# Attention in eight steps of four heads, with three regroupings ahead of it

## What was changed

Attention: a step now covers the four heads of a quad in both softmaxes. Two score products fill banks 2 and 3, one exponential of 128x1024 reads both, and 32 value products follow. Scores of step g+1 wait for the exponential of step g. The work beside the steps is laid out anew over eight steps. In the mixer, four weight splits (chunks 11 to 14) go from VectorE to GpSimd, after its products; weight chunks are fetched once the chunk two before has its high part; the identity tile has a semaphore of its own; the product with the skip sum comes at group 10. The first feed-forward's first normalisation is interleaved with the mixer's residual additions. The fills of attention's constant tiles move from behind the first feed-forward to the kernel's start (`q_blocks`, `q_stack`) and to behind the mixer's `rstd` (the others).

```diff
@@ mixer_sync @@
             for i in range(0, GROUPS // 2):
...
-                    sp.wait_ge(chunk_lo, h + 1)
+                    if h > 1:
+                        sp.wait_ge(chunk_hi, h - 1)
                     sp.dma_start(w_raw[:, bass.ds(h * WCHUNK, WCHUNK)], w_ffn0[h]).then_inc(in_raw[par], 16)
...
@@ mixer_gpsimd @@
+            attn.constants_gpsimd(pool, range(2, 7))
             pool.wait_ge(a_vt, 4)
...
+                    if h == 10:
+                        pool.wait_ge(a_skip, 1)
+                        pool.tensor_tensor(
+                            U[:].rearrange("p k b (h j) -> p (k b h) j", j=GI),
+                            CTXT[:].rearrange("p k b (h j) -> p (k b h) j", j=GI),
+                            SK[:].unsqueeze(2).to_broadcast([P, KC * NSEQ * GROUPS, GI]), ALU.mult).then_inc(a_u, 1)
...
+            for n, h in enumerate(DOWN_CHUNKS):
+                split_lo(pool, h + 1, bass.ds(h * WCHUNK, WCHUNK), down_lo)
+                if n == 1:
+                    ffn0.norm.gpsimd(pool, FIRST)
...
@@ mixer_tensor @@
-            pe.wait_ge(in_const, 16 * 6)
+            pe.wait_ge(in_ident, 16)
...
@@ mixer_vector @@
-                    split_lo(dve, h + 1, bass.ds(h * WCHUNK, WCHUNK), chunk_lo)
+                    if h not in DOWN_CHUNKS:
+                        split_lo(dve, h + 1, bass.ds(h * WCHUNK, WCHUNK), chunk_lo)
...
+                if n == 0:
+                    dve.wait_ge(a_res, 1)
+                    ffn0.norm.stats(dve, FIRST)
+                if n == 1:
+                    ffn0.norm.aggregate(dve, FIRST)
+                    ffn0.norm.variance(dve, FIRST)
+                if n == 2:
+                    ffn0.norm.scale(dve, FIRST)
...
-            PAIR_STEPS = (0, 2, 4, 5, 6, 7, 9, 10)
+            PAIRS = ((0,), (1,), (2,), (3,), (4, 5), (6, 7), (), ())
...
+            def sk_tensor(self, pe, b, par, g):
...
+                if 8 * b + g > 0:
+                    pe.wait_ge(self.skread, 8 * b + g)
+                for n, m in enumerate((mask_hi, mask_lo)):
+                    pe.matmul(ps[:, 2, :].rearrange("p (t q) -> p t q", t=4), ident_r[:],
+                              m[:, par, :].unsqueeze(1).to_broadcast([P, 4, TOK]), start=(n == 0), stop=False)
+                for a in range(2):
+                    mm = pe.matmul(ps[:, 2 + a, :], KAT[:, par, g, a, :], QB[:, g, :, :].rearrange("p t q -> p (t q)"),
+                                   start=(a == 1), stop=True)
+                mm.then_inc(self.sk, 1)
...
@@ the tensor body @@
+                    for g in range(QUADS):
+                        self.sk_tensor(pe, b, par, g)
+                        if g > 0:
+                            self.pv_tensor(pe, b, par, g - 1)
+                        elif out:
+                            self.pv_tensor(pe, b - 1, 1 - par, QUADS - 1)
+                        pairs = self.PAIRS[g] if maxima else ()
+                        for m in pairs[:1]:
+                            self.sq_tensor(pe, b + 1, 1 - par, m)
+                        if g in (0, 1) and late:
+                            self.turn_tensor(pe, b + 1, [self.FAT1 if g else self.FKT1])
+                        if g == 3 and out:
+                            self.project_out_tensor(pe, b - 1)
+                        if g == 3 and front:
+                            self.turn_x_tensor(pe, b + 2)
+                        if g == 4 and front:
+                            self.project_qk_tensor(pe, b + 2)
                             self.project_v_tensor(pe, b + 2)
+                        if g == 5 and front:
                             self.project_a_tensor(pe, b + 2)
+                        for m in pairs[1:]:
+                            self.sq_tensor(pe, b + 1, 1 - par, m)
+                        if g == 6 and maxima:
                             self.max_tensor(pe, b + 1)
+                        if g == 6 and front:
+                            self.turn_tensor(pe, b + 2, [self.FQT0, self.FQT1])
+                        if g == 7 and front:
                             self.turn_tensor(pe, b + 2, [self.FKT0, self.FAT0])
...
@@ the scalar body @@
+                    for g in range(QUADS):
+                        act.wait_ge(self.sk, 8 * b + g + 1)
+                        if 8 * b + g > 1:
+                            act.wait_ge(self.pv, 8 * b + g - 1)
+                        at = 2 * (g % 2)
+                        act.activation(PR[:, at:at + 2].rearrange("p a t q -> p (a t q)"),
+                                       ps[:, 2:4, :].rearrange("p a n -> p (a n)"), ACT.Exp).then_inc(self.skread, 1)
+                        if g == 0 and out:
+                            self.evacuate_scalar(act, b - 1)
...
+                        if g == 2 and out:
+                            self.turned_out_scalar(act, b - 1)
...
@@ the vector body @@
+                        if m == 2 and out:
+                            self.out_rest_vector(dve, b - 1)
...
                         if m == 3 and out:
-                            self.out_rest_vector(dve, b - 1)
-                        if m == 4 and out:
                             self.residual_vector(dve, b - 1)
...
         def _(pool):
+            attn.constants_gpsimd(pool, range(2))
             mixer_gpsimd(pool)
             ffn0.gpsimd(pool, attn.weights_gpsimd)
-            attn.constants_gpsimd(pool)
```

More of the change, by code:

```diff
@@ L205, in program @@
         in_x = [sem("in_x0"), sem("in_x1")]
-        in_ctx, in_const, in_late = sem("in_ctx"), sem("in_const"), sem("in_late")
+        in_ctx, in_const, in_late, in_ident = sem("in_ctx"), sem("in_const"), sem("in_late"), sem("in_ident")
         in_toep = [sem("in_toep0"), sem("in_toep1")]
         in_raw = [sem("in_raw0"), sem("in_raw1")]
-        chunk_hi, chunk_lo, later_lo = sem("chunk_hi"), sem("chunk_lo"), sem("later_lo")
+        chunk_hi, chunk_lo, down_lo, later_lo = sem("chunk_hi"), sem("chunk_lo"), sem("down_lo"), sem("later_lo")
+        DOWN_CHUNKS = range(11, 15)
         consts = sem("consts")
@@ L235, in mixer_sync @@
             sp.dma_start(X[:, 4:8, :], x[4:8].rearrange("b s c -> s b c")).then_inc(in_x[1], 16)
-            sp.dma_start(ident[:], ident_d).then_inc(in_const, 16)
+            sp.dma_start(ident[:], ident_d).then_inc(in_ident, 16)
             sp.dma_start(CTXT[:], ctx_t.rearrange("p (k b s) -> p k b s", k=KC, b=NSEQ)).then_inc(in_ctx, 16)
@@ L254, in mixer_scalar @@
         def mixer_scalar(act):
-            act.wait_ge(in_const, 16 * 6)
+            act.wait_ge(in_const, 16 * 5)
             act.activation(TG[:], G[:], ACT.Tanh).then_inc(gates_ready, 1)
@@ L322, in mixer_vector @@
             st = Steps(dve, a_steps, 0)
-            dve.sem_inc(chunk_lo, 2)
             dve.memset(mhalf[:], -0.5).then_inc(consts, 1)
@@ L341, in mixer_vector @@
                                   ALU.subtract, ALU.mult).then_inc(a_xn, 1)
-            dve.wait_ge(in_const, 16 * 6)
+            dve.wait_ge(in_ident, 16)
+            dve.wait_ge(in_const, 16 * 5)
             dve.tensor_copy(ident_r[:], ident[:]).then_inc(consts, 1)
@@ L663, in d_tensor @@
                     pe.wait_ge(self.res, 1 + b)
+                    if self.layer == 0 and b is FIRST:
+                        pe.wait_ge(down_lo, len(DOWN_CHUNKS))
                 k0, nk = TGROUPS[g]
@@ L685, in tensor @@
                 if self.layer == 0:
-                    pe.wait_ge(chunk_lo, 2 + GROUPS)
+                    pe.wait_ge(chunk_lo, GROUPS - len(DOWN_CHUNKS))
                 else:
@@ L740, in vector @@
                 dve.wait_ge(consts, 6 if self.layer == 0 else 8)
-                self.norm.vector(dve, 0, lambda: None)
+                if self.layer == 1:
+                    self.norm.vector(dve, FIRST, lambda: None)
                 self.x_vector(dve, 0)
@@ L767, in gpsimd @@
             def gpsimd(self, pool, beside=None):
-                self.norm.gpsimd(pool, 0)
+                if self.layer == 1:
+                    self.norm.gpsimd(pool, FIRST)
                 if beside:
@@ L899, in query_blocks_sync @@
                 if b is not FIRST:
-                    sp.wait_ge(self.sk, 16 * (b - 1) + 8 * (part + 1))
+                    sp.wait_ge(self.sk, 8 * (b - 1) + 4 * (part + 1))
                 self.used_up(sp, self.half_front(b), self.FQT1)
@@ L951, in weights_gpsimd, with constants_gpsimd @@
                 pool.tensor_tensor(wa_lo[:], wa_raw[:], wa_hi[:].bitcast(F32), ALU.subtract).then_inc(later_lo, 1)
-            def constants_gpsimd(self, pool):
-                for tile, value in ((QS[:], 0.0), (AS[:], 0.0), (KS[:], 0.0), (QB[:].bitcast(F32), 0.0), (VOUT[:], 0.0),
-                                    (VINN[:], 0.0), (ONES[:], 0.0)):
-                    pool.memset(tile, value).then_inc(self.setup, 1)
[L958 to L962, removed]
+            def constants_gpsimd(self, pool, which):
+                tiles = ((QB[:].bitcast(F32), 0.0), (QS[:], 0.0), (AS[:], 0.0), (KS[:], 0.0), (VOUT[:], 0.0),
```

(96 more changed lines are left out.)

## What the kernel has to compute

```python
x = x + tanh(g_xattn[0]) * long_convolution(layernorm(x), k, skip, ctx, ctx)        # the mixer
x = x + tanh(g_ffn[0])   * moe_8_experts_top2_and_shared(layernorm(x))             # first feed-forward
x = x + tanh(g_xattn[1]) * attention_32_heads(layernorm(x), mask, ctx)             # + second softmax over ctx
x = x + tanh(g_ffn[1])   * moe_64_experts_top6_capacity_128(layernorm(x))          # second feed-forward

# attention, per head of 8 channels, rotary q and k
w   = softmax(q @ k.T / sqrt(8) + mask);            out  = w @ v
w_a = tanh(gate) * softmax(q @ k_ctx.T / sqrt(8));  out += w_a @ v_ctx
```

## Baseline

| | before |
|---|---|
| median of 3 runs | 823.61 us (812.08 to 829.22) |
| the profiled execution, its time | 823.16 us |
| its span | 821.4 us, 14078 instructions |
| PE / PEld busy | 734.4 us (89%) / 577.2 us (70%) |
| DVE / ACT / POOL busy | 415.9 us (51%) / 320.5 us (39%) / 186.1 us (23%) |
| mean granted clock | 0.909 |
| chain that ended last, by engine | PE 76%, DVE 19%, ACT 1%, DMA 1% |

### One profiled run, no edit

How to read it: one execution, slowest core, us unless ns; L and a number is a source line. 1 busy time by engine, 2 the same in 40 slices (tenths; PEclk the granted TensorE clock), 3 DMA queues, 4 the chain that set the end, 5 groups by cost and what they waited for, 6 DMA issues and landing times.

```text
span 821.4 us, 14078 instructions
## 1 busy us (share of the span) xinstructions
PE 734.4 (89%) x5640; PEld 577.2 (70%) x5640; DVE 415.9 (51%) x927; ACT 320.5 (39%) x671; POOL 186.1 (23%) x234
## 2 busy tenths in 40 slices
PE   2795799999979677989899999999898699999998
PEld 2232699999979455667676676666655588888887
DVE  5999555555564243554425345253532455455453
ACT  2122344444424404362616262534444244444442
POOL 3464200000040410231303130312101122222222
PEclk9999599999989957997969696978999699999999
DMA  4353100000000000211111111010111000000000
GB/s 166 88 181 104 51 2 1 1 1 1 1 1 1 21 3 14 58 41 31 41 31 41 31 23 48 12 50 13 53 24 42 1 7 8 7 7 8 1 7 14
DMA packets 20832, 25.37 MB, mean 31 GB/s; under 512 B 2720, under 2 KB 16416, under 8 KB 20512
## 3 DMA queue, kind: packets, MB, share of 16 engines
q1 hardware_dynamic: 20768, 24.47, 10.4%
HBM read 19.75 MB, written 1.05 MB: 25 GB/s over the span
## 4 chain that ended last, share of the span: by engine, by line
PE 76%; DVE 19%; ACT 1%; DMA 1%; issue 1%; SPq 1%; POOL 0%; DVEq 0%; ACTq 0%; PEldq 0%
PE ps L83 16%; PE ps L84 14%; PE ps L85 14%; PE ps L1077 8%; PE ps L1034 5%; PE ps L1061 4%; PE ps L638 4%; PE ps L1063 4%; PE ps L1040 3%; DVE xn_then_rope L1353 3%; DVE row_max L1331 3%; DVE w_lo L230 3%; PE ps L1014 2%; DVE z L365 2%; DVE mixed_t L372 2%
## 5 line engine op out<-in xcount | busy, mean ns | idle before, releaser
L1331 DVE TENSOR_REDUCE row_max<-ps 128x4 f32<-128x512 f32 x128 | 82.1, 684 | 153.8 <-PE ps L1040 153.8
L83 PE MATMUL ps<-w_hi,xt_hi 128*128 128x352 f32 (+4 forms) x368 | 134.1, 364 | 7.6 <-DVE hidden L608 5.7
L1258 ACT ACTIVATE probs<-ps 128x512 f32<-128x512 f32 x128 | 77.0, 603 | 149.0 <-PE ps L1077 87.0
L84 PE MATMUL ps<-w_lo,xt_hi 128*128 128x352 f32 (+4 forms) x368 | 128.3, 349 | 0.0
L85 PE MATMUL ps<-w_hi,xt_lo 128*128 128x352 f32 (+4 forms) x368 | 128.1, 348 | 0.0
L597 ACT ACTIVATE silu_gate<-ps 128x176 f32<-128x176 f32 (+1 forms) x168 | 56.7, 338 | 149.3 <-PE ps L85 149.0
L83 PEld LDWEIGHTS ps<-w_hi,xt_hi 128*128 128x128 f32 x368 | 71.8, 195 | 15.1 <-DVE hidden L608 6.0
L83 PE MATMUL ps<-w_hi,hidden_t_hi 128*128 128x256 f32 (+1 forms) x272 | 82.2, 302 | 0.0
L84 PE MATMUL ps<-w_lo,hidden_t_hi 128*128 128x256 f32 (+1 forms) x272 | 76.5, 281 | 0.0
L85 PE MATMUL ps<-w_hi,hidden_t_lo 128*128 128x256 f32 (+1 forms) x272 | 76.4, 281 | 0.0
L85 PEld LDWEIGHTS ps<-w_hi,xt_lo 128*128 128x128 f32 x368 | 71.9, 195 | 6.0
(11 more groups left out here) (176 smaller groups left out, 1407.2 us busy)
## 6 DMA issues: line engine op xcount, KB each, us to landing
w_raw<-in_w_ffn SPq DMA_DIRECT2D x32, 404.0 KB, 3.2
q_blocks<-q_t SPq DMA_DIRECT2D x64, 48.0 KB
toeplitz<-in_toep SPq DMA_DIRECT2D x16, 128.0 KB, 3.1
residual<-in_x SPq DMA_DIRECT2D x2, 512.0 KB, 4.6
ctx_t<-in_ctx_t SPq DMA_DIRECT2D x1, 1024.0 KB, 6.9
wa_raw<-in_w_attn SPq DMA_DIRECT2D x1, 1024.0 KB, 4.7
q_blocks<-max_t SPq DMA_DIRECT2D x64, 8.0 KB
out<-residual SPq DMA_DIRECT2D x8, 128.0 KB, 1.7
```

What stands on the lines that cost most here:

```text
L83: pe.matmul(out, hi, w_hi, start=first, stop=False)
L84: pe.matmul(out, hi, w_lo, start=False, stop=False)
L1258: act.activation(PR[:, k % 4, :, :].rearrange("p t q -> p (t q)"), ps[:, 2 + k % 2, :], ACT.Exp).then_inc(self.skread, 1)
L1331: dve.tensor_reduce(MX[:, r, part, :, at:at + 2].rearrange("p w j -> p j w"), ps[:, k % 2, :].rearrange("p (j w s) -> p j w s", j=2, w=2), ...
```

## A guess before measuring

The prediction took attention bodies to be bound by TensorE and its granted clock. It summed 30 + 3 + 6 + 1 = 40 us, less 3 us, to a 37 us gain: 786 us, range 760 to 814 us.

## On the chip

New time over old: 0.9556, so faster.

The changed kernel takes 781.55 us (median of 4 runs, 778.51 to 784.48) beside 826.41 us for the kernel before in the same comparison: a ratio of 0.9556, 95% interval 0.9425 to 0.9687. It is faster. The ratio leaves out two of the four runs before (829.22 and 829.31 us), which were over 1.5% slower than the fastest; so it stands for 817.85 to 781.55 us, a gain of 36.3 us. The profiled execution took 784.48 us.

A forecast was written before the change was run, and what follows sets the result against it.

The forecast's parts named there:

- Half of the clock loss comes back, 3.9 us a body: Attention bodies: half-clock running cost TensorE 8.7 and 6.7 us in two bodies; half returns, 3.9 us a body.
- Most of TensorE's wait for VectorE goes, 1 us a body: Attention bodies: spacing the first maximum pairs removes most of the 1.96 us row-maximum wait, 1 us a body.
- Six full bodies at 5 us each: Attention: wait and clock gains together give about 5 us in each of six full bodies, 30 us.
- 3 us lost in the bodies without beside work, where the score pair has no second buffer: Attention bodies without beside work: the score pair lacks a second buffer, so 3 us is subtracted from the 40 us gain.
- Four splits leave VectorE, 3 us net in the mixer, and 1 us from the hidden normalisation: Mixer: 7.1 us of splits leave VectorE's chain, 3 us counted; hiding the first feed-forward normalisation gives 1 us.
- The 7.27 us of a normalisation beside the fills go, 6 us: Outside attention: the 7.27 us a normalisation stood while GpSimd filled constants goes, counted as 6 us.
- The strongest way by which the kernel could have become slower: Attention's 64 steps: TensorE idles about 0.8 us each, clock stays low, giving 860 us; slower by over 2%: 0.07.

## Looking back

### Why the prediction was right, and where its steps missed

The forecast was 786 us, faster; measured were 781.55 us, a ratio of 0.9556 (0.9425 to 0.9687). The cause and the direction were right; that the sum came so near is in part luck. Of 37 us, 27 us were to come from attention (30 less 3), 4 us from the mixer with the normalisation behind it, and 6 us from the first feed-forward; by the two traces attention gave 33.3 us, the mixer cost 1.9 us, and the first feed-forward gave 7.9 us. Errors of opposite sign cancelled.

**The main cause.** In the kernel before, TensorE stood 1.96 us near the start of each of attention's five full bodies (a body is the work of one sequence, a full one has all the work for the sequences before and after it beside its steps), waiting for VectorE's row maxima behind two divisions. It was then granted half clock for 10 us in the first of them and some 14 to 17 us in the others (in the second from 409.50 us to 426.72 us, where products of full pace begin). The change puts the maximum pairs one step apart, so that wait does not arise. With the spacing alone (VectorE's work between the pairs moved to suit it), still in 16 steps, the kernel took 790.91 us beside 818.77 us, and its bodies 38.10 us beside 44.22 us, at a grant of 1.00. With the kernel before and only idle TensorE time filled by eight useless products, it took 794.95 us and the bodies 38.83 us at 1.00. With the changed kernel and the pairs put back, it took 830.39 us; two pairs of a body then waited 2.12 us each, at grants of 0.85 to 0.88.

**"Half of the clock loss comes back, 3.9 us a body": the direction held, the size was too small.** Read as a mix of full and half clock, the grants of the five bodies before (0.88, 0.81, 0.84, 0.81, 0.81) mean 75.5 us at half pace, a loss of 37.7 us or 7.5 us a body; after (1.00 and four times 0.95) it is 15.1 us, a loss of 1.5 us a body. By this reading 6.0 us came back, not 3.9 us. It is an estimate, and somewhat high: with the pairs spaced in 16 steps, the same products at 1.00 took TensorE 35.90 us and not 42.16 us, so that the clock's loss before was nearer 6.3 us a body (7.3 us in the bodies at 0.81, which the forecast put at 8.7 us). In the changed kernel a body at 1.00 has 34.1 us of busy time and the five have 35.3 us on average, so 1.2 us stay lost and some 5 us came back.

**"Most of TensorE's wait for VectorE goes, 1 us a body": wrong as a sum.** The wait for the row maxima went, but TensorE's idle time in a body is 2.26 us after and was 2.07 us before. Waits of 0.78 and 1.30 us, for the transposed maxima and for the stacked queries, stand in its place. The idle time moved and was cut in two; it did not shrink. That the body is still shorter by 6.67 us is the clock's doing (some 5 us) and the wider steps' (1.7 us).

**Six full bodies at 5 us each: it was five.** From attention's first normalisation to the first division nothing changed (88.43 us before, 88.47 us after); the five full bodies after it gained 33.4 us. Five times 6.67 us made up for the sixth that was counted at 5 us.

**"3 us lost in the bodies without beside work, where the score pair has no second buffer": in sum it came to nothing.** The stretch of the last body but one grew from 32.57 to 34.69 us, that of the last shrank from 20.56 to 18.45 us. TensorE's waits in the last but one were for row maxima (1.38 us twice) and for a transfer (2.27 us), none for an exponential, and its grant was 0.90 for 1.00 before. In the last body one score pair, one exponential of 1.03 us and the next score pair follow each other with nothing between, and this was no slower than the two banks in turn, both at a grant of 1.00.

**The wider steps themselves.** No sum was given for them. At a grant of 1.00 the body with 16 spaced steps lasts 38.10 us, the body with eight 36.34 to 36.37 us, so they are worth 1.7 us; four of five bodies of the changed kernel ran at 0.95 and lasted 37.8 to 37.9 us, which leaves a quarter of a microsecond of it beside the spaced 16 steps.

**"Four splits leave VectorE, 3 us net in the mixer, and 1 us from the hidden normalisation": missed.** The first feed-forward's first product came 1.85 us later, at 93.71 us. The splits that stayed on VectorE took 22.0 us, all sixteen had taken 21.0 us: they now meet GpSimd's products and end 0.85 us after those end. The fills that were moved beside the mixer's normalisation stretched it from 2.83 to 5.98 us, though the mixer's first product of VectorE (`z`) then came only 0.44 us later, and the first feed-forward's normalisation, hidden among the mixer's last additions, met GpSimd's own splits and took 1.97 us, not 0.41 us. What put the splits and GpSimd's products into step was not tried.

**"The 7.27 us of a normalisation beside the fills go, 6 us": right in these two traces.** The first feed-forward is 7.86 us shorter from its first product on. The runs also show that the price was not fixed: the same normalisation beside the same fills, with the same code up to there, took 7.27 us in the kernel before and in the one with the pairs spaced in 16 steps, 8.70 us in the one with the filled wait, and 1.82 us with attention's part alone. What set it was not tried.

The strongest way by which the kernel could have become slower, TensorE idle 0.8 us in each step behind an exponential in ScalarE's queue, did not occur in the full bodies: none of their steps waits for an exponential.

### What to carry to other kernels

Where the granted clock falls below 1.0 in an otherwise busy stage, look for the single longest wait ahead of the fall: what it costs is the half-clock stretch behind it, here 10 to 17 us after 1.96 us. Spacing what caused the wait took 6.1 us off a body here, and filling it with useless products 5.4 us, more than the wider steps were worth (1.7 us); the idle total with the spacing stayed as it was. And work moved to GpSimd is only off VectorE's path if the two don't then meet on instructions that hold each other up: here 12 splits took VectorE longer (22.0 us) than 16 had (21.0 us).

### What the runs showed of the hardware that was not expected

How long half clock lasted was not set by the length of the wait in front of it alone. After 1.96 us of waiting it lasted 17.2 us in one body (10 us in the body before that, after 1.97 us), in the kernel before the change, although TensorE was busy throughout; the busy time of that stretch (length, TensorE's busy time and instructions, ..., the grant 0.50):

```profile
409.50:426.70 17.20, 17.20 (x111) 12.48 (x112) 5.31 (x11) 2.82 (x6) 2.55 (x2) 0.50 0.14 37
```

After 2.12 us, in the changed kernel with the pairs put back, it lasted 6.5 us; waits of 0.83 and 0.64 us, in the kernel with 16 spaced steps, left the grant of their body at 1.00. In the changed kernel, the same waits of 0.78 and 1.30 us stand in bodies at 1.00 and at 0.95. The Trainium skill, page "TensorE: Matmul & The Clock Gate", section "What's actually happening", states that the clock has two levels, 1.2 and 2.4 GHz. The products of 128x256 that follow each other 0.21 to 0.22 us apart in the stretch above and 0.12 us apart elsewhere agree.

VectorE did not always get its turn when one fill of GpSimd ended and the next began. In four kernels with the same ten fills, the normalisation of 0.41 us that met them ended 0.14 or 0.15 us after the second fill (1.82 us), after the fifth (7.27 us, in two kernels), or after all of them (8.70 us). The last of these, in the kernel with the filled wait, and GpSimd's last fill:

```profile
224.06 8.70 DVE L409 TENSOR_SCALAR xn_f<-residual,mean_var,rstd 128x256 f32<-128x256 f32 x1 [0.74 <-POOL rstd L421]
...
232.50 0.12 POOL L962 MEMSET ones_between<- 128x8 f32 x1
```
